# Norms, maps and scales in two pieces of node columns, five bf16 quads in the message sums, and a third part computed on GpSimd

## The diff under test

`SPLIT` grows from three quads to five (20 of 25 columns in three bf16 parts, five in float32). The third part (`low`) of each split quad moves from VectorE to GpSimd. Norms, the square of the map and its scaling work on two pieces, columns 0 to 15 and 16 to 24; the squares of a norm move from VectorE to ScalarE, the mean's scaling is joined with the subtraction, and transposes and the second layer's first product wait for a piece. In the last scales ScalarE computes relu and its square, which VectorE made from the mask. P is split straight from PSUM without the float32 copy. The self messages are evicted quad by quad, and the first spread waits for them quad by quad; several float32 products are cut into halves of their output rows. The core of the diff:

```diff
-SPLIT = (0, 1, 2)
+SPLIT = (0, 1, 2, 3, 4)
+PIECES = [slice(0, 16), slice(16, NB)]
...
@@ gpsimd
+            def low(g, k, q):
+                i, at_b = split_slot(q)
+                pool.wait_ge(s_mid_set, nth(len(SPLIT) * g + i))
+                nc.gpsimd.tensor_tensor(H3[k][:, at_b, 2, :], Hs[k][:, 4 * q:4 * q + 4, :], H3[k][:, at_b, 1, :],
+                                        ALU.subtract).then_inc(s_low_set, 1)
+
+            def low_parts(g, k):
+                pool.wait_ge(s_sum_done, nth(g - 2))
+                for q in SPLIT:
+                    low(g, k, q)
...
@@ scalar
+            def squares_of_norm():
+                for b in PIECES:
+                    square(C[:, b, :], A[:, b, :])
+                answer(ACT.Sqrt)
...
-                square(B[:, :, :], MU)
+                for b in PIECES:
+                    square(B[:, b, :], MU[:, b, :])
...
                 square(B[:, :, :], sums_ps[l])
+                if l == 1:
+                    nc.scalar.activation(C[:, :, :], sums_ps[l], ACT.Relu).then_inc(relu_squared, 1)
+                    sc.wait_ge(relu_squared, 1)
+                    nc.scalar.activation(C[:, :, :], C[:, :, :], ACT.Square).then_inc(relu_squared, 1)
                 answer(ACT.Sqrt)
...
-                        nc.scalar.activation(quad(PQ, c), pq_ps[c], ACT.Copy).then_inc(p_set, 1)
-                        sc.wait_ge(p_set, c + 1)
-                        nc.scalar.activation(quad(P3, c)[:, :, 0, :], quad(PQ, c), ACT.Copy).then_inc(p_first, 1)
+                        nc.scalar.activation(quad(P3, c)[:, :, 0, :], pq_ps[c], ACT.Copy).then_inc(p_first, 1)
...
-            sc.wait_ge(self_ps, 1)
-            for c in range(0, NB, 4):
-                n = min(4, NB - c)
-                ps = PS[:, 128 * c:128 * c + 500][:, 0:PN * n].rearrange("f (b p) -> f b p", b=n)
-                last = nc.scalar.activation(RT[:, 0:N].rearrange("f (p b) -> f b p", b=NB)[:, c:c + n, :],
-                                            ps, ACT.Relu)
-            last.then_inc(self_set, 1)
+            for c, bs in enumerate(QUADS):
+                sc.wait_ge(self_ps, c + 1)
+                nc.scalar.activation(RT[:, 0:N].rearrange("f (p b) -> f b p", b=NB)[:, bs[0]:bs[-1] + 1, :],
+                                     bank(c)[:, 0:PN * len(bs)].rearrange("f (b p) -> f b p", p=PN),
+                                     ACT.Relu).then_inc(self_set, 1)
...
@@ vector
             def layer_norm(dst, source):
-                link(ve.tensor_reduce(row(T1), source, X, ALU.add))
-                ts(row(T1), row(T1), 1.0 / F, ALU.mult)
-                tt(dst, source, wide(row(T1)), ALU.subtract)
-                tt(C[:, :, :], dst, dst, ALU.mult)
-                link(ve.tensor_reduce(row(T2), C[:, :, :], X, ALU.add))
+                for b in PIECES:
+                    link(ve.tensor_reduce(row(T1)[:, b], source[:, b, :], X, ALU.add))
+                for b in PIECES:
+                    link(ve.scalar_tensor_tensor(dst[:, b, :], wide(row(T1), b), -1.0 / F, source[:, b, :],
+                                                 ALU.mult, ALU.add))
+                    ask_square()
+                for i, b in enumerate(PIECES):
+                    squares_ready(len(PIECES) - 1 - i)
+                    link(ve.tensor_reduce(row(T2)[:, b], C[:, b, :], X, ALU.add))
                 ask(ve.tensor_scalar(a_, row(T2), 1.0 / F, 1e-5, ALU.mult, ALU.add))
                 link(ve.reciprocal(row(T1), s_))
-                link(ve.scalar_tensor_tensor(dst, dst, 0.0, wide(row(T1)), ALU.max, ALU.mult))
+                for b in PIECES:
+                    link(ve.scalar_tensor_tensor(dst[:, b, :], dst[:, b, :], 0.0, wide(row(T1), b), ALU.max, ALU.mult))
+                    ve.sem_inc(norm_in, 1)
...
-                tt(C[:, :, :], MU, y, ALU.mult)
                 ask_square()
-                link(ve.tensor_reduce(row(Z), C[:, :, :], X, ALU.add))
+                tt(C[:, PIECES[1], :], MU[:, PIECES[1], :], y[:, PIECES[1], :], ALU.mult)
+                ask_square()
+                squares_ready(1)
+                tt(C[:, PIECES[0], :], MU[:, PIECES[0], :], y[:, PIECES[0], :], ALU.mult)
                 squares_ready()
                 link(ve.tensor_reduce(row(Q_), B[:, :, :], X, ALU.add))
 
                 tt(row(T2), row(T), row(Q_), ALU.mult)
-                tanh_scale(row(T), row(NX), row(T2))
+                post(ve.tensor_scalar(a_, row(T2), MIN_NORM, None, ALU.max))
+                link(ve.tensor_reduce(row(Z), C[:, :, :], X, ALU.add))
+                take()
...
-                rest(g, k, SPLIT[0])
-                if ahead:
-                    destination_onehots(1 - k, 0)
-                low(g, k, SPLIT[0])
-                rest(g, k, SPLIT[1])
-                if ahead:
-                    destination_onehots(1 - k, 1).then_inc(s_spread_set, 1)
-                low(g, k, SPLIT[1])
-                rest(g, k, SPLIT[2])
+                for q in SPLIT:
+                    rest(g, k, q)
+                    if ahead and q < 2:
+                        last = destination_onehots(1 - k, q)
+                    if ahead and q == 1:
+                        last.then_inc(s_spread_set, 1)
                 if ahead:
                     sum_onehots(g + 1, 1 - k)
-                low(g, k, SPLIT[2])
...
@@ tensor
-                last = mm(o, W1ab[:, :], HT[:, bs[0]:bs[-1] + 1, :].rearrange("f b p -> f (b p)"),
-                          start=True, stop=True)
-            last.then_inc(self_ps, 1)
-            pe.wait_ge(self_set, 1)
+                for half in halves:
+                    last = mm(o[half, :], W1ab[:, half], HT[:, bs[0]:bs[-1] + 1, :].rearrange("f b p -> f (b p)"),
+                              start=True, stop=True)
+                last.then_inc(self_ps, 1)
...
                 for q, bs in enumerate(QUADS):
+                    if not from_second(g):
+                        pe.wait_ge(self_set, q + 1)
```

More of the change, by code:

```diff
@@ L177, in gnn_kernel @@
         at[0] += NB * 3 * HID // 2 - NB * HID - GT * W
-        qs = [carve(HID, bf16, HR).rearrange("p (a h) -> p a h", h=HID) for _ in range(2)]
+        qs = [arena[0:HR, early - GT * HID * 2 + (25 + i) * HID:early - GT * HID * 2 + (26 + i) * HID].bitcast(bf16)
+              .rearrange("p (a h) -> p a h", h=HID) for i in range(2)]
         OTs = [carve(NB * NS // 2, bf16, PN).rearrange("p (b s) -> p b s", s=NS) for _ in range(2)]
@@ L252, in gnn_kernel @@
         squares_read = sem("squares_read")
+        relu_squared = sem("relu_squared")
         fin_ps, fin_set, out_stored = sem("fin_ps"), sem("fin_set"), sem("out_stored")
@@ L422, in store_table @@
             def store_table(l):
-                sp.wait_ge(xt_set, l + 1)
+                sp.wait_ge(xt_set, len(PIECES) * (l + 1))
                 sp.dma_start(xt_d.rearrange("(p b) f -> p b f", b=NB), A[:, :, :]).then_inc(xt_stored, 16)
@@ L454, in _ @@
                 load_sources(0)
-                sp.wait_ge(norm_in, 2)
+                sp.wait_ge(norm_in, 2 * len(PIECES))
                 load_destinations(0)
@@ L582, in _ @@
                 any_gather(2, p_d, GP[0])
+            def low(g, k, q):
[7 more added lines that the diff above has]
+                    low(g, k, q)
+            with pool.If(fast == 1):
+                turns(pool, low_parts)
         @block.scalar
@@ L659, in _ @@
             nc.scalar.activation(fieldT[:, :, 2, :], twice(wT[:, :]), ACT.Copy).then_inc(w_first, 1)
-            answer(ACT.Sqrt)
+            def squares_of_norm():
+                for b in PIECES:
+                    square(C[:, b, :], A[:, b, :])
+                answer(ACT.Sqrt)
+            squares_of_norm()
             square(C[:, :, :], A[:, :, :])
@@ L711, in _ @@
                     nc.scalar.activation(quad(PQ, c), pq_ps[c], ACT.Copy).then_inc(p_set, 1)
+                    sc.wait_ge(p_set, c + 1)
+                    sc.sem_inc(p_rest, 1)
             with sc.If(fast == 1):
@@ L785, in ask_square, with squares_ready @@
                 ve.sem_inc(square_asked, 1)
-            def squares_ready():
-                ve.wait_ge(square_set, n_square[0])
+            def squares_ready(later=0):
+                ve.wait_ge(square_set, n_square[0] - later)
             P_ = slice(0, PN)
@@ L796, in _, with both, each @@
             SS, S, NX, ATN, T, Q_, Z, T1, T2, T3, AC, BC = range(12)
+            def both(i):
+                return rows[P_, i:i + 2, :]
+            def each(i):
+                return row(i).unsqueeze(1).broadcast_to([PN, 2, NB])
             def tt(o, i, j, op):
@@ L816, in tanh_scale, with wide @@
                 tt(o, norm, row(T1), ALU.mult)
-            def wide(r):
-                return r.unsqueeze(2).broadcast_to([PN, NB, F])
+            def wide(r, b=slice(0, NB)):
+                return r[:, b].unsqueeze(2).broadcast_to([PN, b.stop - b.start, F])
             def layer_norm(dst, source):
```

(98 more changed lines are left out.)

## The computation

```python
h = jnp.maximum(_layernorm(x, axis=-1), 0.0)
x = x + _L0_gnn_ref(h, edge_index, edge_weight, W0, b0, W1, b1)
h = jnp.maximum(_layernorm(x, axis=-1), 0.0)
x = x + _L1_gnn_ref(h, edge_index, W1, b1, W2, b2)

# _L0: two hyperbolic layers
def hgnn_layer(x, W, b, src, dst, w, ...):
    h = hyp_linear(x, W, b, c)     # proj(mobius_add(mobius_matvec(W, x), b))
    xt = logmap0(h)
    agg = segment_sum(xt[src] * w[:, None], dst)
    h = proj(expmap0(agg))
    return proj(expmap0(relu(logmap0(h))))

# _L1: messages; own loop included
edge_features = jnp.concatenate([x[src], x[dst]], axis=-1)
h = jax.nn.relu(edge_features @ W1 + b1)      # 128 wide
edge_out = h @ W2 + b2
agg = segment_sum(edge_out, dst); counts = segment_sum(1, dst)
return agg / jnp.clip(counts, 1.0)[:, None]
```

## Where the time went without the edit

| | us |
|---|---|
| median of 3 runs | 1208.23 (1206.75 to 1208.87) |
| the profiled execution | 1208.75, span 1206.9 |

### Profiler output for the unedited kernel

One profiled execution on the slowest core, in us unless ns is written; L12 is line 12 of the kernel. 1 busy time (PEld: TensorE's weight loads), 2 busy tenths in 40 slices (PEclk: granted clock), 3 DMA queues, 4 the chain that ended last, 5 costly groups with the idle time before them and its releaser, 6 DMA issues.

```text
span 1206.9 us, 53493 instructions
## 1 busy us (share of the span) xinstructions
PE 1038.3 (86%) x22006; PEld 960.3 (80%) x22006; DVE 998.4 (83%) x1478; ACT 668.8 (55%) x1837; POOL 27.6 (2%) x28
## 2 busy tenths in 40 slices
PE   2079888898989898638996679999999999999997
PEld 2058778787777777437996569999999999999997
DVE  8889999999999999275665868888888888888884
ACT  5348888888888888310001565555555555555552
POOL 7000000000000000100000000000000000000000
PEclk9579999999999999859997779999999999999999
DMA  2002232323232322759940345444444444444440
GB/s 80 0 33 117 101 124 93 124 93 124 93 124 93 124 101 116 317 204 335 422 166 30 104 139 172 149 155 160 157 158 158 158 157 158 157 152 159 151 147 28
DMA packets 44875, 169.96 MB, mean 141 GB/s; under 512 B 19440, under 2 KB 19766, under 8 KB 44827
## 3 DMA queue, kind: packets, MB, share of 16 engines
q1 hardware_dynamic: 44827, 169.28, 38.7%
HBM read 121.11 MB, written 48.14 MB: 140 GB/s over the span
## 4 chain that ended last, share of the span: by engine, by line
PE 52%; DVE 33%; issue 8%; DVEq 4%; ACT 2%; DMA 0%; POOL 0%; POOLq 0%; ACTq 0%
PE PS L1507 17%; PE PS L1509 11%; PE PS L1382 8%; DVE arena L1008 7%; PE PS L1527 7%; DVE arena L985 5%; PE PS L1522 5%; DVE arena L993 4%; DVE arena L971 3%; DVE arena L980 2%; DVEq L354 2%; PE PS L1461 1%; PE PS L1413 1%; DVE Cw L799 1%; DVE rows L799 1%
## 5 line engine op out<-in xcount | busy, mean ns | idle before, releaser
L1507 PE MATMUL PS<-arena 125*128 125x128 bf16 x3600 | 343.8, 219 | 6.3 <-ACT RT L736 6.2
L1507 PEld LDWEIGHTS PS<-arena 125*128 125x128 bf16 x3600 | 249.9, 97 | 11.2 <-issue 6.9
L1382 PE MATMUL PS<-arena,A 125*64 125x72 f32 x4800 | 180.4, 231 | 72.3 <-DVE aggTw L1019 40.8
L1382 PEld LDWEIGHTS PS<-arena,A 125*64 125x64 f32 x4800 | 166.5, 139 | 81.7 <-issue 29.1
L631 ACT ACTIVATE arena<-arena 128x72 bf16<-128x72 bf16 x864 | 216.9, 343 | 2.1 <-DVE arena L993 2.1
L750 ACT ACTIVATE arena<-PS 128x512 bf16<-128x512 f32 (+2 forms) x336 | 171.9, 543 | 82.8 <-PE PS L1509 82.8
L743 ACT ACTIVATE arena<-arena 128x512 bf16<-128x512 f32 x144 | 90.8, 631 | 152.8 <-DVE arena L1226 152.7
L1509 PE MATMUL PS<-arena 108*128 108x128 bf16 x1200 | 166.9, 220 | 0.0
L1509 PE MATMUL PS<-arena,HTw 108*128 108x128 bf16 x1200 | 165.8, 219 | 0.0
L1367 PE MATMUL PS<-arena 128*128 128x72 bf16 x3600 | 126.7, 199 | 0.0
L1367 PEld LDWEIGHTS PS<-arena 128*128 128x128 bf16 x3600 | 120.7, 100 | 4.9
(11 more groups left out here) (189 smaller groups left out, 1340.0 us busy)
## 6 DMA issues: line engine op xcount, KB each, us to landing
adjacency<-arena SPq DMA_DIRECT2D x48, 900.0 KB, 3.6
arena<-adjacency SPq DMA_DIRECT2D x46, 900.0 KB, 7.6
Bw<-slot_rows SPq DMA_DIRECT2D x48, 800.0 KB, 4.1
Cw<-slot_rows SPq DMA_DIRECT2D x48, 700.0 KB, 4.3
arena<-q_table SPq DMA_DIRECT2D x144, 18.0 KB
q_table<-arena SPq DMA_DIRECT2D x6, 336.0 KB
slot_rows<-slot_row SPq DMA_DIRECT2D x49, 13.0 KB
x_sb<-in_x SPq DMA_DIRECT2D x1, 700.0 KB
```

Of the source, the lines that this page charges most:

```text
L1382: last = mm(sums[half, :], A[:, b, :], adjacency[0:PN, b, :], start=(b < 2), stop=(b >= NB - 2))
L1507: mm(ps, OTs[k][:, b, :], P3[:, b, part, :], start=(part == 0), stop=False)
```

## Forecast, written ahead of the run

The prediction took TensorE to bound the message stage and VectorE passes to rule between the stages. Its terms summed as -12 - 10 - 3 - 4 + 5 = -24 us, so 1184 us, range 1171 to 1201.

## On the chip

The kernel now needs 1.7% less time.

| | us | ratio to before (95% interval) |
|---|---|---|
| before | 1208.55 (1206.75 to 1212.28) | 1 |
| after | 1187.97 (1187.12 to 1191.54) | 0.9831 (0.9800 to 0.9863) |

The account below looks back on a forecast made before the run.

Parts of the forecast that it names:

- Cheaper sums: Message stage: eight more node columns per group go from four float32 to three bf16 passes, 12 us off in 48 groups.
- 5 us for contention: Message stage: 5 us given back because GpSimd's identical-size operations ranged from 0.9 to 4.0 us beside a busy VectorE.
- VectorE has 8.2 us of work per group and stays off the path: Message stage: VectorE's changed work comes to about 8.2 us per group of 9.8 us, so it does not bound.
- Norms, maps and scales, 10 us: Between the stages: squares on ScalarE in pieces save VectorE passes of 1.83 us; with earlier transposes and first apply, about 10 us.
- 3 us for P's copies: Before the first spread: the P chain loses a 0.49 us copy in each of seven quads, 3 us.
- 4 us for the evictions: Before the first spread: 5.04 us of self-message evictions no longer end before it starts, 4 us saved.
- The feared other side: Message stage: GpSimd and VectorE slow each other, VectorE beyond 10.6 us per group, 24 us or more added; slower: chance 0.06.

## Afterwards

### Why the prediction was right in its total and where it was off

The forecast was 1184 us in a range of 1171 to 1201, faster with a chance of 0.91; the kernel took 1187.97 us instead of 1208.55, a ratio of 0.9831 (0.9800 to 0.9863). **The main cause is TensorE's message sums**: eight more of 25 node columns are summed in bf16, which shortened the message stage (48 groups of edges) by 8.5 us, the largest part. With three split quads instead of five the stage went from 492.8 back to 501.5 us, that of the kernel before, and the run to 1197.7 us. It needs GpSimd: with five quads and all third-part subtractions on VectorE the kernel took 1216.9 us, slower than before (ratio 1.0051). The rest is 6 us from norms, maps and scales and 5 us ahead of the first spread, from the evictions of the self messages; the last 1.8 us lie in the two layers, whose same work varied by more than that from one execution to another.

**Cheaper sums, 12 us less 5 us for contention: right.** The saving was put at 31 ns per column and group. In every kernel TensorE takes 7.08 us of a group to spread; from the start of the sums to the next spread it is 3.07 us before and 2.91 us in the changed kernel. So there the period of a group is 0.16 us shorter, and when GpSimd's subtraction was narrowed to 4 of 128 features it was 0.24 us shorter (9.91 against 10.15 us), which is 11.6 us in 48 groups. So TensorE's 12 us were sized well; the changed kernel realises 8.5 us, and 3.8 us of its stage came free when GpSimd was quiet.

**"VectorE has 8.2 us of work per group and stays off the path": this step failed.** As a sum for VectorE alone 8.2 us was too high: it was busy for 8.3 us a group before, and one subtraction less and one-hots 0.3 us shorter leave some 7.3 us; with GpSimd's subtractions narrowed it measured 7.5 us (304 of 400 us). In the changed kernel it is busy for 375 us of 400, 9.4 us per group, and with 0.58 us of waits for ScalarE it sets the period of 9.99 us. The prediction allowed 5 us for contention in the total but kept VectorE off the path; contention put it on the path. One group shows how. VectorE first, then GpSimd (start us, us):

```profile
1142.64 0.90 DVE L1262 TENSOR_TENSOR arena<-ramp1b,slot_dst 128x1440 bf16<-128x1440 bf16 x1
1143.45 1.49 DVE L1265 TENSOR_TENSOR arena<-ramp,slot_dst 128x360 f32<-128x360 f32 x1
1145.18 1.63 DVE L1251 TENSOR_SCALAR arena<-Bw,colp 125x3200 bf16<-125x3200 bf16 x1
1146.73 0.68 DVE L1272 SCALAR_TENSOR_TENSOR arena<-PS,arena 128x512 f32<-128x512 f32 x1
```

```profile
1142.70 3.26 POOL L590 TENSOR_TENSOR arena<-arena 128x512 bf16<-128x512 f32 x2
```

The first one-hot starts 0.06 us ahead of GpSimd's subtraction and keeps its 0.90 us; that subtraction takes 1.85 us, against 1.15 us at best. The second starts behind it and takes 1.49 us instead of 0.53 us: it ends 0.4 us after GpSimd's ended at 1144.55 us. The third takes 1.63 us instead of 1.05 us behind the next subtraction. Whoever starts second waits; these rows differ from a full stop by 0.2 us at most. The remainder that reads PSUM keeps its 0.68 us in every kernel. The Trainium skill, page "SBUF — State Buffer", section "Who interferes with whom", gives this rule: the port pair shared by VectorE and GpSimd is an exclusive lock for a whole instruction, taken by VectorE with two SBUF inputs or in a two-port mode, and not with one SBUF input outside such a mode. These rows agree.

**Norms, maps and scales, 10 us: right in sign, too large.** With this part undone the kernel took 1194.7 us, 6.8 us more, and its chain gives 6.5 us; the chains of before and after give 6 us. A pass of 1.83 us over the node table moved to ScalarE is not a pass saved:
- First norm and map: 0.8 us shorter together. The norm by itself ended 1.1 us *later* (at 20.1 instead of 19.0 us): its second scaling pass, over 9 columns, took 2.32 us beside a GpSimd operation of the start-up work that ran from 17.29 to 19.47 us. In three of the five other executions with this norm the pass started 0.3 us ahead of that operation and took 0.77 us, and the norm ended at 18.5 us. So its end depends on who comes first.
- Second norm: 0.8 us shorter, as the chain shows ScalarE's square of the first piece (1.07 us) where VectorE's pass stood.
- Last scales: 1.2 us shorter; ScalarE's relu and square, 1.40 and 1.55 us, stand on the chain one after the other.
- Second map: 3.2 us shorter up to the first product, the largest of these. Here the reduction of the cross terms runs while ScalarE computes the root and tanh, and the first product of layer two starts with a piece, 1.8 us before the second piece would be ready.

**Ahead of the first spread, 3 us for P's copies and 4 us for the evictions: 5.3 us measured, wrongly shared out.** With both put back the kernel took 1193.4 us and the first spread started 6.1 us later; even then ScalarE was done with the split of P 1.8 us before the self products ended. So the copies gave at most 0.7 us and the evictions about 6 us. What hid the copies were the self products: 10.4 us at a granted clock of 0.5 in the changed kernel, where in the kernel before the first six instructions, of 14 twice as wide, ran at a clock of 1.00 in 3.03 us. In the changed kernel the clock had been 1.00 with TensorE fully busy, then TensorE stood idle for 1.04 us, waiting for VectorE's first remainder of P, and it fell within a microsecond of the first product. The gap is not the whole cause: with the norms, maps and scales put back there was none, and the clock stayed at 1.00 for the first 5 us of these products and then fell to 0.50 as well; they took 7.9 us. So an earlier fall goes with the gap, worth 2.5 us at most, and why the clock falls within these products stays open. Halving these products isn't the reason: in one piece they took 10.3 us at the same clock.

**The feared other side, 1215 us by mutual slowing, did not come.** Contention cost VectorE 1.9 us per group (7.5 to 9.4 us). That is 1.2 us beyond the forecast 8.2 us, short of the 10.6 us per group that the slow outcome needed.

### What to carry to other kernels

Moving work to an idle engine is not free for the engine that it leaves: here five GpSimd subtractions freed 3.0 us of VectorE's time per group (at a pitch of 0.60 us) and added some 1.8 us to its one-hots. In such a kernel count the GpSimd instructions and the VectorE instructions that they lengthen (here the one-hots) as one resource, and put beside GpSimd those that it leaves alone (here those that read PSUM). Before counting a saved copy or pass, ask which parallel chain ends next after it: the self products hid the copies, and ScalarE's squares took the place of most of the passes. Do not carry the granted clock of a batch of products over from the kernel before: the self products had 1.00 for their first 5 us there, and 0.50 from within their first microsecond on here.

### What the runs showed of the hardware

- A GpSimd subtraction of 512 columns (float32 and bf16 in, bf16 out) takes 1.15 us at best, 1.44 us in the median and 1.86 us at most beside VectorE's one-hots.
- VectorE instructions with two SBUF inputs or one bf16 source at 3,200 columns were lengthened by up to 0.96 us (0.53 to 1.49 us) where a GpSimd subtraction had started before them, those with one PSUM input not at all (0.68 us).
- In the sums TensorE took 31.3 ns for each further float32 pass (1.80 us for 52, 0.80 us for 20) and some 33 ns for each further bf16 product of 72 columns. A pass costs nearly the same in both, so a column gains by having three products instead of four passes: 26 ns by these figures, 10 us in 48 groups, where 11.6 us were measured with GpSimd's subtractions narrowed.
- TensorE's granted clock fell to 0.50 during the self products (500 columns, float32) in all eight kernels, though TensorE was busy in them: within a microsecond of the first one where TensorE had stood idle for 0.9 to 1.4 us just before, and some 5 us behind it where it had not.
